# One shared PSUM ring in place of two, long products emptied a slot later, query scores first

## The chip, the cores and the metric

The kernel runs on one core of a Trainium2 chip. The metric is device time in microseconds (us), the median of several executions; lower is better. Engines: PE (TensorE: matmuls), DVE (VectorE), ACT (ScalarE), POOL (GpSimd), and SP, whose queue issues the DMAs. Each engine runs its own instructions in program order and waits for others at semaphores.

## The reference

Input x is 8 sequences of 512 tokens of width 256; a context of the same shape is shared by two layers. Each layer is cross-attention (16 heads of 16) and a feed-forward block of 1024 hidden units. Layer 0's block is routed: each token keeps 4 of 16 groups of 64 hidden units.

```
x = x + L0_xattn(layernorm(x), ctx, ctx, mask)     # softmax(q k^T / 4) v, 16 heads
x = x + L0_ffn(layernorm(x))                       # router top-4 of 16 blocks, relu
x = x + L1_xattn(layernorm(x), ctx, ctx)
x = x + L1_ffn(layernorm(x))                       # gelu
```

Everything is fp32 at the borders. The mask of these inputs keeps every pair.

## The kernel before

**Work units.** A *run* is one sequence in one layer: 16 runs, r = 0 to 15. A run has 4 *groups* of 4 heads, so there are 64 groups. The program is written as *steps* t of 8 *slots* s; one group enters per step. Four steps, 32 slots, are one run's *cycle*. This text numbers a slot by its place in the cycle, 0 to 31: 8 * (t mod 4) + s.

**A slot.** In every slot PE makes two 128x512 *query scores* (`query_scores`, L514; queries on partitions, only for the row maxima) and two *key scores* (`key_scores`, L530; keys on partitions, of the group two steps back). DVE takes the maxima of the first (`maxima`, L838), ACT the exponentials of the second (`exponential`, L733). In odd slots PE then multiplies a quarter group of exponentials by V (`times_v`, L543, the "pv").

**What is laid into the slots.** Once a step, in slot s = 1, the maxima are turned (`max_rows`, "m"). Once a cycle: the tokens are turned ("x", slots 8 and 12), V is projected ("v", slots 10 and 14), q and k are projected ("p", slots 16, 20, 24, 28), attention's output is projected ("o", slots 2 and 6), and for layer 0's feed-forward block tokens are turned ("y", slots 17 and 19), router logits made ("l", 23) and turned ("t", 25), and penalties turned ("n", 29). The block's two products run in *pieces*: the first product of a chunk of 128 hidden units ("h") has 3 pieces, the second has 4 (one for each 128 tokens); `place_pieces` (L109) lays 1 to 3 pieces into each slot. Layer 1's feed-forward block comes after all attention, in a tail.

**PSUM.** There are 8 banks of 128x512 fp32. Before: a query ring `ps_q` of 4 banks (queries, v, o, t) that DVE empties, a key ring `ps_k` of 3 (keys, m, x, p, y, l, n) that ACT empties, and `ps_o` for pv. While a feed-forward block runs (steps 11 to 44, and the tail: *narrow*) two banks of `ps_q` hold the second product's sums (`ps_y`) and the last of `ps_k` holds the first product (`ps_h`), so each ring has two banks. Outside (*wide*) they have 4 and 3. A product takes the next bank of its ring and waits until the one that used it last is emptied (`key_bank`, L499; `query_bank`, L507). ACT empties p in the slot of its product, DVE v and o too; h is emptied by ACT in the slot after its last piece, after that slot's two exponentials (L809 to L813).

**Others on the path.** POOL splits q and k and the hidden units into high and low parts (`parts`, `hidden_halves`); SP writes and reads scratch in HBM. DVE's `reciprocals` (L883) waits in slot 7 of every second step for a DMA of denominators.

Of the kernel before, what the change touches and what calls it, by code (L numbers as in the profile page):

```python
# [5 lines left out]
P = 128  # L6
# [10 lines left out]
DH = 16  # L17
# [17 lines left out]
def merged(nc, ins, out, B, S, D, FF):  # L35
# [20 lines left out]
    F_PARTS, S_PARTS = 3, 4  # L56
# [3 lines left out]
    F_STATS, F_TURN, F_START = 9, 10, 11  # L60
# [3 lines left out]
    NARROW = (F_START, TB * (B - 1) + F_START + 6)  # L64
# [30 lines left out]
    def pieces_of(r):  # L95

        for c in range(NC):
            yield from (("f", r, c, i) for i in range(F_PARTS))
            q, d = (r, c - 1) if c else (r - 1, NC - 1)
            yield from (("s" if q >= 0 else None, q, d, i) for i in range(S_PARTS))  # L100

    def pieces_in(u):

        p = u % 32
        if p in (2, 6, 10, 14, 16, 20, 24, 28):
            return 2
        return 3 if p % 2 == 0 else 1

    def place_pieces():  # L109
        placed, u = {}, 8 * F_START + 7  # L110
        stream = [x for r in range(B) for x in pieces_of(r)]
        stream += [("s", B - 1, NC - 1, i) for i in range(S_PARTS)]
        while stream:
            n = pieces_in(u)
            placed[u], stream = stream[:n], stream[n:]
            u += 1
        for r in range(B, RUNS):
            for c in range(NC):
                placed[8 * (TAIL + r - B) + c] = [("f", r, c, i) for i in range(F_PARTS)]
                if c or r > B:  # L120
                    q, d = (r, c - 1) if c else (r - 1, NC - 1)
                    placed[8 * (TAIL + r - B) + c] += [("s", q, d, i) for i in range(S_PARTS)]
        placed[8 * (TAIL + B)] = [("s", RUNS - 1, NC - 1, i) for i in range(S_PARTS)]
        return placed

    PIECES = place_pieces()
    F_DONE = {u: (x[1], x[2]) for u, xs in PIECES.items() for x in xs if x[0] == "f" and x[3] == F_PARTS - 1}
    Y_DONE = {u: x[1] for u, xs in PIECES.items() for x in xs if x[0] == "s" and x[2] == NC - 1 and x[3] == S_PARTS - 1}

# [3 lines left out]
    def key_turns():  # L133

        order = []
        for t in range(T_FIRST, T_LAST):
            for s in range(8):
                g, n0 = group_at(t, KS_LAG), len(order)
                if g is not None:
                    order += [("s", g, s // 2, 2 * (s % 2) + a) for a in range(2)]  # L140
                g = group_at(t, MR_LAG)
                if g is not None and s == 1:
                    order.append(("m", g))
                r = at_step(t, TURN)
                if r is not None and s in (0, 4):
                    order.append(("x", r, s // 4))
                for m in range(2):
                    r = at_step(t, PROJ + m)
                    if r is not None and s in (0, 4):
                        order.append(("p", r, m, s // 4))  # L150
                r = ffn_at(t, F_TURN, -1)
                if r is not None and s in (1, 3):
                    order.append(("y", r, s // 2))
                if r is not None and r < B and s == 7:
                    order.append(("l", r))
                r = ffn_at(t, F_TURN + 1, 0)
                if r is not None and r < B and s == 5:
                    order.append(("n", r))
                steps.extend([t] * (len(order) - n0))
        return {key: n for n, key in enumerate(order)}  # L160

    def query_turns():

        order = []
        for t in range(T_FIRST, T_LAST):
            for s in range(8):
                g, n0 = group_at(t, SM_LAG), len(order)
                if g is not None:
                    order += [("s", g, s // 2, s % 2, a) for a in range(2)]
                r = at_step(t, VAL)  # L170
                if r is not None and s in (2, 6):
                    order.append(("v", r, s // 4))
                r = at_step(t, OUT)
                if r is not None and s in (2, 6):
                    order.append(("o", r, s // 4))
                r = ffn_at(t, F_TURN + 1, 0)
                if r is not None and r < B and s == 1:
                    order.append(("t", r))
                steps.extend([t] * (len(order) - n0))
        return {key: n for n, key in enumerate(order)}  # L180

    def bank_plan(steps, wide):

        bank, before, last, at = [], [], {}, 0
        for n, t in enumerate(steps):
            at = (at + 1) % (2 if narrow(t) else wide)
            bank.append(at)
            before.append(last.get(at))
            last[at] = n
        return bank, before  # L190

    def spare_turns(steps, bank):


        early = [n for n, t in enumerate(steps) if bank[n] >= 2 and t < NARROW[0]]
        late = [n for n, t in enumerate(steps) if bank[n] >= 2 and t >= NARROW[1]]
        return early[-1], late[0], late[-1]

    steps = []
    KTURN = key_turns()  # L200
    KBANK, KBEFORE = bank_plan(steps, 3)
    K_EARLY, K_BACK, K_LATE = spare_turns(steps, KBANK)
    steps = []
    QTURN = query_turns()
    QBANK, QBEFORE = bank_plan(steps, 4)
    Q_EARLY, Q_BACK, Q_LATE = spare_turns(steps, QBANK)

# [4 lines left out]
    XTURN = [KTURN["x" if kind == "a" else "y", r, 1] for _, (kind, r) in XSEQ]  # L212

    with ExitStack() as ctx:
# [72 lines left out]
        ps_q = ctx.enter_context(nc.psum_tensor("ps_q", [P, 4, S], F32))  # L287
        ps_k = ctx.enter_context(nc.psum_tensor("ps_k", [P, 3, S], F32))
        ps_o = ctx.enter_context(nc.psum_tensor("ps_o", [P, S], F32))
        ps_y = ps_q[:, 2:4, :].rearrange("p r (t d) -> p r t d", t=2)  # L290
        ps_h = ps_k[:, 2, :]
# [15 lines left out]
        hfilled, h32d, hhi, hlo = sem("hfilled"), sem("h32d"), sem("hhi"), sem("hlo")  # L307
# [18 lines left out]
        def _(sp):  # L326
# [5 lines left out]
            def load_c(r):  # L332
                if r > 0:
                    sp.wait_ge(kfilled, KTURN["p", r - 1, 1, 1] + 1)
                    sp.wait_ge(qfilled, QTURN["v", r - 1, 1] + 1)
                b = r % B
                sp.dma_start(cT[:, :, :], ctxT[:, :, b * S:(b + 1) * S]).then_inc(c_in, 16)

            def load_wqk(l):
                if l > 0:  # L340
                    sp.wait_ge(kfilled, KTURN["p", B - 1, 1, 1] + 1)
                sp.dma_start(wq[:, :, :], ins["wq"][l].rearrange("(k p) c -> p k c", p=P)).then_inc(wqk_in, 16)
                sp.dma_start(wk[:, :, :], ins["wk"][l].rearrange("(k p) c -> p k c", p=P)).then_inc(wqk_in, 16)
# [823 lines left out]
```

## Time and profile before

| | |
|---|---|
| median of 3 runs | 1504.82 us (1503.98 to 1507.1) |
| profiled execution | 1517.68 us, span 1515.6 us |
| PE busy | 1316.0 us (87%) |
| DVE, ACT, POOL busy | 56%, 53%, 39% |
| mean granted TensorE clock | 0.969 |

```profile
PE   2889988898888988889888898898989998999998
ACT  1266555555555555545555454566657667544443
DVE  3877756465464654646546464576667776143432
PEclk8799989999999999999999999999989999899999
```

Each digit is a tenth of the busy share in one of 40 equal slices, in the last line the granted clock in tenths. Narrow steps are slices 6 to 25 or so, the second wide stretch 26 to 33, the tail 34 to 39.

### The profile page before, as it was taken

The page shows a single profiled execution, that of the slowest core. Times are in us where ns is not written, and L with a number is a line of the kernel's source. Part 1 is how long each engine was busy: PE and PEld are TensorE (multiplying, and loading weights), DVE is VectorE, ACT ScalarE, POOL GpSimd, SP SyncE. Part 2 cuts the span into 40 slices and gives each one's busy share as a digit, 9 for nine tenths or more (in the row PEclk, how much of TensorE's full clock was granted, in tenths as well). Part 3 has the DMA queues.
Part 4 walks back from the last instruction along what each step waited for, and adds up shares of the span by engine and source line. Part 5 has one row for each costly group of instructions (what it writes and reads, how often), then busy time and mean ns, then how long its engine had stood idle before and what let it go on. Part 6 is the DMA issues. An engine that isn't in the chain of part 4 may idle for free.

```text
span 1515.6 us, 22339 instructions
## 1 busy us (share of the span) xinstructions
PE 1316.0 (87%) x7607; PEld 636.8 (42%) x7670; DVE 848.5 (56%) x1601; ACT 797.5 (53%) x1490; POOL 592.1 (39%) x707
## 2 busy tenths in 40 slices
PE   2889988898888988889888898898989998999998
PEld 1322324444444444444444444432232322588887
DVE  3877756465464654646546464576667776143432
ACT  1266555555555555545555454566657667544443
POOL 6444533534435344443444432334242211443430
PEclk8799989999999999999999999999989999899999
DMA  5344432142221313214122141325344341010000
GB/s 150 95 113 121 116 91 51 57 92 64 77 51 57 92 52 80 65 54 91 53 76 58 43 91 54 89 78 124 96 109 108 91 113 38 29 43 15 15 28 29
DMA packets 107250, 111.62 MB, mean 74 GB/s; under 512 B 19840, under 2 KB 86144, under 8 KB 107136
## 3 DMA queue, kind: packets, MB, share of 16 engines
q1 hardware_dynamic: 107136, 110.16, 28.1%
q8 instruction: 64, 1.05, 0.3%
q14 instruction: 50, 0.41, 0.1%
HBM read 63.21 MB, written 46.66 MB: 72 GB/s over the span
## 4 chain that ended last, share of the span: by engine, by line
PE 70%; ACT 8%; DMA 6%; DVE 5%; issue 5%; POOL 3%; SPq 2%; ACTq 0%; DVEq 0%; POOLq 0%
PE ps_o L551 14%; PE ps_q L660 12%; PE ps_k L644 12%; PE ps_k L537 9%; PE ps_k L578 7%; ACT probs L738 6%; PE ps_q L589 5%; PE ps_q L522 4%; PE ps_q L601 3%; DVE nmax L844 3%; DMA oscr<-oraw 2%; PE ps_k L566 2%; DMA stack<-img 2%; DMA img<-qhl 1%; DVE hT L891 1%
## 5 line engine op out<-in xcount | busy, mean ns | idle before, releaser
L844 DVE TENSOR_REDUCE nmax<-ps_q 128x1 bf16<-128x512 f32 x1024 | 652.9, 686 | 398.1 <-PE ps_q L522 396.1
L738 ACT ACTIVATE probs<-ps_k 128x512 f32<-128x512 f32 x1024 | 552.9, 598 | 433.7 <-PE ps_k L537 433.7
L551 PE MATMUL ps_o<-probs,v_sb 128*32 128x512 f32 x2048 | 277.7, 614 | 6.0 <-ACT oraw L774 3.6
L522 PE MATMUL ps_q<-stack 48*128 48x512 f16 x1024 | 225.1, 388 | 37.5 <-DVE nmax L844 19.8
L537 PE MATMUL ps_k<-stack 49*128 49x512 f16 x1024 | 230.5, 390 | 25.0 <-ACT probs L738 17.2
L660 PE MATMUL ps_q<-w,hT 128*128 128x256 f32 x1536 | 239.0, 294 | 9.4 <-DVE hT L891 7.4
L644 PE MATMUL ps_k<-xnTf,w 128*128 128x512 f32 x768 | 234.7, 428 | 0.0
L660 PEld LDWEIGHTS ps_q<-w,hT 128*128 128x128 f32 x1536 | 203.1, 188 | 48.6 <-issue 28.0
L537 PEld LDWEIGHTS ps_k<-stack 49*128 49x128 f16 x1024 | 56.2, 93 | 333.3 <-ACT probs L738 152.0
L644 PEld LDWEIGHTS ps_k<-xnTf,w 128*128 128x128 f32 x768 | 133.8, 189 | 57.6 <-issue 38.8
L780 ACT ACTIVATE h<-ps_k,b 128x512 f32<-128x512 f32 x128 | 88.3, 690 | 100.6 <-PE ps_k L644 83.4
L1055 POOL CAST qhl<-q 128x512 f16<-128x512 f32 x64 | 39.0, 610 | 260.3 <-ACT q L768 245.3
L891 DVE TENSOR_TENSOR hT<-h,hT 128x512 fp32r<-128x512 f32 x64 | 56.8, 887 | 135.7 <-ACT hT L785 135.7
L768 ACT ACTIVATE q<-ps_k,bqk 128x512 f32<-128x512 f32 x64 | 44.0, 688 | 102.0 <-PE ps_k L578 87.0
L1079 POOL CAST hT<-h 128x512 fp32r<-128x512 f32 x64 | 39.0, 610 | 131.4 <-ACT h L780 131.4
L1021 POOL TENSOR_SCALAR rstd<-mv 128x4 f32<-128x4 f32 x32 | 7.7, 242 | 202.0 <-DVE mv L881 201.9
L589 PE MATMUL ps_q<-wv,cT 128*128 128x256 f32 x256 | 72.8, 434 | 15.0 <-DVE nmax L844 14.6
L522 PEld LDWEIGHTS ps_q<-stack 48*128 48x128 f16 x1024 | 60.1, 95 | 61.3 <-DVE nmax L844 33.3
L1064 POOL TENSOR_TENSOR oT<-num,rbc 128x512 f32<-128x512 f32 x32 | 40.9, 1278 | 108.9 <-DMA num<-oscr 108.9
L1081 POOL TENSOR_TENSOR hT<-h,hT 128x512 fp32r<-128x512 f32 x64 | 81.4, 1272 | 5.2
L601 PE MATMUL ps_q<-wo,oT 128*128 128x256 f32 x256 | 62.9, 389 | 16.9 <-DVE nmax L844 16.2
L1057 POOL TENSOR_TENSOR qhl<-q,qhl 128x512 f16<-128x512 f32 x64 | 74.0, 1157 | 5.1
(81 smaller groups left out, 1068.6 us busy)
## 6 DMA issues: line engine op xcount, KB each, us to landing
img<-qhl SPq DMA_DIRECT2D x192, 128.0 KB
stack<-img SPq DMA_DIRECT2D x64, 384.0 KB, 6.0
oscr<-oraw SPq DMA_DIRECT2D x64, 256.0 KB, 6.0
cT<-in_ctx SPq DMA_DIRECT2D x16, 512.0 KB, 3.8
rbc<-rscr SPq DMA_DIRECT2D x32, 256.0 KB
num<-oscr SPq DMA_DIRECT2D x32, 256.0 KB
x_sb<-in_x SPq DMA_DIRECT2D x8, 512.0 KB, 4.8
wraw<-in_L_ffn_w SPq DMA_DIRECT2D x32, 128.0 KB, 2.3
```

The lines of the kernel that those rows point to most:

```text
L522: last = pe.matmul(out_ap, stack[rows, q, qt * P:(qt + 1) * P], stack[rows, k, :], start=True, stop=not masked)
L537: last = pe.matmul(out_ap, stack[rows, k, kt * P:(kt + 1) * P], stack[rows, q, :], start=True, stop=not masked)
L551: last = pe.matmul(ps_o[32 * j:32 * (j + 1), :], v_sb[:, r % 2, kt * H + (g % TB) * G + j, :], probs[:, n % 3, j, :], start=(kt == 0), sto ...
L578: last = pe.matmul(bank, (wq, wk)[kind][:, k, m * P:(m + 1) * P], xnT[:, k, :] if kind == 0 else cT[:, k, :], start=(k == 0), stop=(k == K ...
L589: last = pe.matmul(bank[:, tt * D:(tt + 1) * D], cT[:, k, at], wv[:, k, :], start=(k == 0), stop=(k == KT - 1))
L601: last = pe.matmul(bank[:, tt * D:(tt + 1) * D], oT[:, k, at], wo[:, k, :], start=(k == 0), stop=(k == KT - 1))
L644: last = pe.matmul(ps_h, w1[:, a, k, c * P:(c + 1) * P], xnTf[:, r % 2, b, k, :], start=(part == 0 and k == 0), stop=(r >= B and part == 2 ...
L660: last = pe.matmul(ps_y[:, tt // 2, tt % 2, :], hT[:, c % 2, a, tt * P:(tt + 1) * P], w2[:, b, c, :], start=(c == 0 and m == 0 and tt % 2 ...
L738: act.activation(probs[:, e % 3, j, :], ps_k[:, KBANK[n], :], ACT.Exp, scale=1.0 / DH**0.5).then_inc(kdrained, 1)
L780: act.activation(h32[:, :], ps_h, ACT.Relu if r < B else ACT.Gelu, bias=b1[:, layer_of(r), c:c + 1]).then_inc(h32d, 1)
L844: dve.tensor_reduce(nmax[:, g % 2, c:c + 1], ps_q[:, QBANK[n], :], AX_X, ALU.max).then_inc(qdrained, 1)
L1081: pool.tensor_tensor(hT[:, c % 2, 1, :], h32[:, :], hT[:, c % 2, 0, :].bitcast(F32), ALU.subtract).then_inc(hlo, 1)
```

## The change

Three things. (1) One ring `ps` of 7 banks, 5 while narrow, takes queries, keys and every other product, the first product of the feed-forward block among them; `ps_y` keeps two banks. (2) The first product of a chunk runs whole in one slot (`F_SLOTS`), the second product's quarters are laid out by `place_second`, one of them ahead of the slot's other products. (3) p, l and h (ACT) and v and o (DVE) are emptied one slot after their product, behind that slot's exponentials or maxima; PE makes a slot's queries before its keys. POOL takes p's result one slot later (s in (1, 5) in place of (0, 4)).

```diff
-    F_STATS, F_TURN, F_START = 9, 10, 11
+    F_STATS, F_TURN, F_START = 9, 10, 12
+    F_SLOTS = (0, 4, 8, 12, 18, 22, 26, 30)
-    NARROW = (F_START, TB * (B - 1) + F_START + 6)
+    NARROW = (F_START, TB * (B - 1) + F_START + 5)
+    RING, RING_WIDE = 5, 7
...
+    def place_second():
+        placed, u = {}, 0
+        for r in range(RUNS):
             for c in range(NC):
+                if r < B:
+                    u = max(u, first_slot(r, c) + 3)
+                if r < B and c == 0 and r > 0:
+                    u = max(u, done + 2)
+                for tt in range(TB):
+                    if r >= B:
+                        u = first_slot(r, c) + 1
+                    else:
+                        while len(placed.get(u, ())) >= (0 if u % 32 in F_SLOTS else 1 if u % 2 == 0 else 2):
+                            u += 1
+                    placed.setdefault(u, []).append((r, c, tt))
...
+    def slot_turns(t, s):
+        g = group_at(t, SM_LAG)
+        if g is not None:
+            yield from ((("s", g, s // 2, s % 2, a), "dve", 0) for a in range(2))
+        g = group_at(t, KS_LAG)
+        if g is not None:
+            yield from ((("e", g, s // 2, 2 * (s % 2) + a), "act", 0) for a in range(2))
...
+            yield ("m", g), "act", 0
...
+                yield ("p", r, m, s // 4), "act", 1
...
+            yield ("o", r, s // 4), "dve", 1
...
+        if 8 * t + s in F_AT:
+            yield ("h", *F_AT[8 * t + s]), "act", 1
+    def turn_tables():
...
+                    at = (at + 1) % (RING if narrow(t) else RING_WIDE)
+                    bank[key], before[key] = at, last.get(at)
+                    last[at] = key
+                scores = [x for x in turns if x[0][0] in "es"]
+                others = [x for x in turns if x[0][0] not in "es" and not x[2]]
+                for key, eng, _ in scores + late + others:
+                    drained[eng][key] = len(drained[eng])
+                late = [x for x in turns if x[2]]
...
+            def bank_of(key):
+                if key == Y_BACK:
                     pe.wait_ge(yout, 2 * B)
+                if BEFORE[key] is not None:
+                    emptied(BEFORE[key])
+                return ps[:, BANK[key], :]
...
             def step(t, masked):
                 for s in range(8):
+                    g = group_at(t, SM_LAG)
+                    if g is not None:
+                        query_scores(g, s // 2, s % 2, masked and g < NG // 2)
                     g = group_at(t, KS_LAG)
                     if g is not None:
                         key_scores(g, s // 2, s % 2, masked and g < NG // 2)
-                    g = group_at(t, SM_LAG)
-                    if g is not None:
-                        query_scores(g, s // 2, s % 2, masked and g < NG // 2)
+                    seconds = S_AT.get(8 * t + s, [])
+                    lead = 1 if t < TAIL else 0
+                    for r, c, tt in seconds[:lead]:
+                        second_product(r, c, tt)
...
-                    for kind, r, c, part in PIECES.get(8 * t + s, ()):
-                        if kind == "f":
-                            first_product(r, c, part)
-                        elif kind == "s":
-                            second_product(r, c, part)
+                    if 8 * t + s in F_AT:
+                        first_product(*F_AT[8 * t + s])
+                    for r, c, tt in seconds[lead:]:
+                        second_product(r, c, tt)
                     if pv_at(t, s) is not None:
                         times_v(*pv_at(t, s))
...
-                    if 8 * t + s - 1 in F_DONE:
-                        hidden(*F_DONE[8 * t + s - 1])
+                    u = 8 * t + s - 1
+                    for m in range(2):
+                        r = at_step(u // 8, PROJ + m)
+                        if r is not None and u % 8 in (0, 4):
+                            projected(r, m, u % 8 // 4)
+                    r = ffn_at(u // 8, F_TURN, -1)
+                    if r is not None and r < B and u % 8 == 7:
+                        logit_rows(r)
+                    if u in F_AT:
+                        hidden(*F_AT[u])
                     g = group_at(t, MR_LAG)
                     if g is not None and s == 1:
                         max_rows(g)
...
                     r = at_step(t, OUT)
-                    if r is not None and s in (2, 6):
+                    if r is not None and s in (3, 7):
                         outputs(r, s // 4)
```

The hunk before the last is ACT's program, with the two exponentials of the slot ahead of it; the last is DVE's, behind the slot's maxima (`values` moves in the same way).

## Rows read from the trace of the kernel before

**Rows 1.** Page, part 1: engine, busy us, share of the span, instructions.

```profile
PE 1316.0 (87%) x7607; PEld 636.8 (42%) x7670; DVE 848.5 (56%) x1601; ACT 797.5 (53%) x1490; POOL 592.1 (39%) x707
```

**Rows 2.** PE's waits, 186 to 985 us: who waited for whom: us, times, longest.

```profile
PE ps_k L558 <- ACT probs L738: 18.4, 33, 0.6
PE ps_k L578 <- ACT probs L738: 17.1, 34, 0.6
PE ps_q L601 <- DVE nmax L844: 15.3, 17, 1.4
PE ps_k L566 <- ACT probs L738: 15.0, 31, 0.6
PE ps_q L589 <- DVE nmax L844: 13.2, 16, 0.9
PE ps_k L610 <- POOL xnTf L1072: 12.9, 8, 1.6
PE ps_k L624 <- ACT probs L738: 3.9, 7, 0.6
```

**Rows 3.** Timeline, slot 1: start us, us, engine line, op [idle before <-releaser].

```profile
700.23 0.39 PE L537 MATMUL ps_k<-stack 49*128 49x512 f16 x2
700.66 1.08 ACT L738 ACTIVATE probs<-ps_k 128x512 f32<-128x512 f32 x2 [1.17 <-PE ps_k L537]
701.40 0.22 PE L558 MATMUL ps_k<-identb,nmax 128*16 128x128 bf16 x1 [0.56 <-ACT probs L738]
701.63 0.69 ACT L780 ACTIVATE h<-ps_k,b 128x512 f32<-128x512 f32 x1
```

**Rows 4.** Timeline, slot 2 and the ends of slots 2 and 4.

```profile
703.09 0.39 PE L537 MATMUL ps_k<-stack 49*128 49x512 f16 x2
703.32 0.38 PE L522 MATMUL ps_q<-stack 48*128 48x512 f16 x2
703.73 1.29 DVE L844 TENSOR_REDUCE nmax<-ps_q 128x1 bf16<-128x512 f32 x2 [1.23 <-PE ps_q L522]
704.57 1.97 PE L601 MATMUL ps_q<-wo,oT 128*128 128x256 f32 x8 [0.88 <-DVE nmax L844]
706.19 1.05 PE L660 MATMUL ps_q<-w,hT 128*128 128x256 f32 x6
707.17 0.39 PE L537 MATMUL ps_k<-stack 49*128 49x512 f16 x2
...
710.99 0.70 PE L660 MATMUL ps_q<-w,hT 128*128 128x256 f32 x3
711.63 0.39 PE L537 MATMUL ps_k<-stack 49*128 49x512 f16 x2
```

**Rows 5.** Timeline of PE, wide: slots 18 and 19, then slot 21.

```profile
1142.92 0.39 PE L537 MATMUL ps_k<-stack 49*128 49x512 f16 x2
...
1145.01 1.07 PE L551 MATMUL ps_o<-probs,v_sb 128*32 128x512 f32 x8 [0.41 <-issue]
1146.01 0.39 PE L537 MATMUL ps_k<-stack 49*128 49x512 f16 x2
...
1148.46 0.39 PE L537 MATMUL ps_k<-stack 49*128 49x512 f16 x2
...
1148.99 1.06 PE L551 MATMUL ps_o<-probs,v_sb 128*32 128x512 f32 x8
1149.99 0.39 PE L537 MATMUL ps_k<-stack 49*128 49x512 f16 x2
```

**Rows 6.** Timeline, wide, slots 7 to 10: DVE, then PE.

```profile
1123.02 0.35 DVE L886 RECIPROCAL rec<-den 128x32 f32<-128x32 f32 x1 [6.99 <-DMA den<-oscr]
...
1123.98 1.20 PE L522 MATMUL ps_q<-stack 48*128 48x512 f16 x2 [4.88 <-DVE nmax L844]
```

**Rows 7.** Windows: length; busy us of PE, PEld, DVE, ACT, POOL; granted clock; DMA.

```profile
206.00:210.00 4.00, 3.03 (x22) 0.90 (x21) 1.49 (x3) 1.91 (x4) 2.92 (x3) 0.93 0.02 5
210.00:214.00 4.00, 3.74 (x16) 0.54 (x12) 3.31 (x16) 2.56 (x5) 0.01 (x1) 0.50 0.87 158
765.00:769.00 4.00, 2.37 (x16) 0.98 (x14) 1.55 (x3) 1.47 (x3) 3.92 (x4) 1.00 0.17 56
```

More of the change, by code:

```diff
@@ new lines, in turn_tables @@
+    def turn_tables():
+        filled, drained = {"act": {}, "dve": {}}, {"act": {}, "dve": {}}
+        bank, before, last, at, late = {}, {}, {}, 0, []
+        for t in range(T_FIRST, T_LAST + 1):
+            for s in range(8):
+                turns = list(slot_turns(t, s)) if t < T_LAST else []
+                for key, eng, _ in turns:
+                    filled[eng][key] = len(filled[eng])
+                    at = (at + 1) % (RING if narrow(t) else RING_WIDE)
[6 more added lines that the diff above has]
+                late = [x for x in turns if x[2]]
+        return filled, drained, bank, before
@@ L136, in key_turns, with spare_turns @@
+    FILLED, DRAINED, BANK, BEFORE = turn_tables()
+    KF, QF, KD, QD = FILLED["act"], FILLED["dve"], DRAINED["act"], DRAINED["dve"]
+    def spare_turns():
+        before_first, after, before_last = {}, None, {}
         for t in range(T_FIRST, T_LAST):
             for s in range(8):
-                g, n0 = group_at(t, KS_LAG), len(order)
-                if g is not None:
-                    order += [("s", g, s // 2, 2 * (s % 2) + a) for a in range(2)]
-                g = group_at(t, MR_LAG)
@@ L142, in key_turns @@
[L142 to L170, printed above, removed]
-                if r is not None and s in (2, 6):
[L172 to L206, printed above, removed]
+                for key, _, _ in slot_turns(t, s):
+                    if BANK[key] >= RING and t < NARROW[0]:
+                        before_first[BANK[key]] = key
+                    if BANK[key] >= RING and t >= NARROW[1]:
+                        after = after or key
+                        before_last[BANK[key]] = key
@@ L211, in merged @@
     XI = {key: i for i, (_, key) in enumerate(XSEQ)}
-    XTURN = [KTURN["x" if kind == "a" else "y", r, 1] for _, (kind, r) in XSEQ]
+    XTURN = [KF["x" if kind == "a" else "y", r, 1] for _, (kind, r) in XSEQ]
     with ExitStack() as ctx:
@@ L562, in turn @@
                 pe.wait_ge(xnd, TB * XI[kind, r] + 2 * half_ + 2)
-                bank = key_bank(KTURN[key, r, half_])
+                bank = bank_of((key, r, half_))
                 for tt in range(2):
@@ L657, in second_product @@
                     if n % (NC * B) == 0:
-                        pe.wait_ge(qdrained, (Q_LATE if r else Q_EARLY) + 1)
+                        for key in Y_BEFORE_LAST if r else Y_BEFORE_FIRST:
+                            emptied(key)
                 for m, (a, b) in enumerate(((0, 0), (0, 1), (1, 0))):
@@ L819, in _ @@
                         turned_x(r, s // 4)
-                    for m in range(2):
-                        r = at_step(t, PROJ + m)
-                        if r is not None and s in (0, 4):
-                            projected(r, m, s // 4)
                     r = ffn_at(t, F_TURN, -1)
@@ L826, in _ @@
                         turned_xf(r, s // 2)
-                    if r is not None and r < B and s == 7:
-                        logit_rows(r)
                     r = ffn_at(t, F_TURN + 1, 0)
```

275 lines of the change are left out of this document (125 added, 150 removed).

## The prediction

> **What bounds the kernel now.** I read the share of busy time first: PE 87%, the next engine 56% [rows 1]. PE sets the time, and what can be won is in its idle time, so the second view is PE's waits, narrowed to the narrow stretch, where nearly all the named ones lie. There 33 + 34 + 17 + 31 + 16 + 8 + 7 = 146 waits make 18.4 + 17.1 + 15.3 + 15.0 + 13.2 + 12.9 + 3.9 = 95.8 us, and all but the 8 of L610 are for a bank of a two-bank ring [rows 2]. The third view, the timeline of single slots, shows how one comes about: m takes the bank of the slot's first key score and starts at 701.40 - 700.23 = 1.17 after the slot's start [rows 3]; o takes that of its first query and starts after 1.48 [rows 4]. An instruction that nothing holds starts 0.53 after the slot's start (pv, 1148.46 to 1148.99) [rows 5]. So the waits cost 0.64 and 0.95; the listed idle times, 0.56 and 0.88, are some 0.08 shorter, as they count from the scores' modelled end. With 146 x 0.08 = 12 the waits are worth 108 us of the 1515.6 us span.
>
> **Work.** Matmuls, exponentials, maxima and evacuations are the same in number and shape. Only waits change, so I count those that go and those that come, in 8 narrow cycles, some 6.5 wide ones, and the tail.
>
> **What goes.** In the ring of five a fifth product of a slot takes the bank used five turns back, the last key of the slot before, long emptied. All the waits of [rows 2] go where the turn before in that bank is a score: bounds 0 and 108 us. I take all 108, L610 included (it comes under a longer wait, below).
>
> **What comes, narrow.** Writing the ring out by hand for a cycle: slot 0 gives its queries, keys and h banks 2, 3, 4, 0, 1; slot 1 gives its four scores 2, 3, 4, 0, and m bank 1, which is h's. A small product that follows a long one in the next slot always meets its bank, five turns on, and the long one is now emptied late: ACT's program has the two exponentials of slot 1 ahead of h, and m behind it. The small ones so placed are m in slots 1 and 9 (behind h), m in 17 and 25 (behind p), y in 19 and l in 23 (behind h), p in 24 (behind l), n in 29 (behind p): 8 a cycle.
>
> When is that bank free? ACT's first exponential starts 0.43 after the keys (700.23 to 700.66), h 0.97 later (701.63), and lasts 0.69 [rows 3]; PE starts some 0.14 after an end (the first exponential, one of two issued 0.97 / 2 apart in 1.08 in all, ends near 701.26, m starts at 701.40). The keys now start 0.23 after the queries (703.09 to 703.32, the order turned round) [rows 4]. Sum: 0.23 + 0.43 + 0.97 + 0.69 + 0.14 = 2.46 after the slot's start. Six of the eight come behind a leading second product, which costs 0.34 (two with the way to the scores 0.98, one 0.64) [rows 4]; PE reaches them at 0.53 + 0.34 = 0.87 and waits 1.59. The two others (19, 24) are reached at 0.53 and wait 1.93. A cycle: 6 x 1.59 + 2 x 1.93 = 13.4 us. Behind PE's wait are that slot's other second product and pv, and all later scores; ACT and DVE idle with it, so nothing runs beside it.
>
> Smaller waits come too: o in slot 2 is emptied by DVE in slot 3 (two maxima from 0.41, 1.29, then an evacuation that I take as long as h's, 0.69, then 0.15: 2.54 [rows 3, 4]), and slot 4's first query, in its bank, comes after some 2.1: about 0.5; the x and h of slots 8 and 12 need the slot's own first query emptied: about 0.35 each; the rest is below 0.2 each. I take 2 us a cycle, bounds 0 and 4. Narrow in all: 8 x (13.4 + 2) = 123 us come, 108 go: +15 (bounds -1 to +31).
>
> The leading second product also puts one more change of the array's shape into the six slots. The rows price a change at 0.98 - 2 x 0.34 = 0.30 on the way to the scores [rows 4]; I take nothing, as PE would stand waiting for ACT then. With that cover gone it is 8 x 6 x 0.3 = 14 us. The Trainium skill's "TensorEngine Tiling (Array Packing)", Key Properties, says that changing the tiling mode drains the engine; by that rule alone those 14 us come on top, by the rows' order of events they lie inside the wait.
>
> **What comes, wide.** Seven banks are less than two slots here. A plain odd slot lasts 1.53 (1148.46 to 1149.99) [rows 5]; a long product of the slot before is emptied in it only by 2.46 (ACT) or 2.54 (DVE), and the ring written out shows that the slot after meets that bank at its second, third or first turn. So it waits about 2.5 - 1.53 - 0.15 = 0.8 at 8 places a cycle (4 p, 2 o, 2 v), where banks were free before. Some waits for ACT go in exchange, so I take 0.4 net for six of them. For the p's of slots 16 and 24 more hangs on it: in slot 18 a query and both keys stand behind the wait, ACT's exponentials and the copy of the finished sums behind these, and pv behind the copy. Slots 18 and 19 take 3.09 now (1142.92 to 1146.01, pv at 1145.01) [rows 5]; I get keys at 1.03, copy ready at 1.03 + 0.43 + 0.97 + 0.59 + 0.14 = 3.16 (the copy taken as about an exponential), pv's 1.0: 4.16, so +1.07, twice. A cycle: 2.1 + 2.4 = 4.5, of which o's 0.8 is partly hidden behind DVE's wait for denominators [rows 6]; I take 3.7. Times 6.5: 24 us (bounds 0, if DVE is behind anyway, and 8 x 0.8 x 6.5 = 42).
>
> DVE's wait for denominators (6.99 us; PE then stood 4.88) [rows 6] stays, but PE gets less far: it stopped at slot 10's first query, now at slot 9's first key, which takes the bank of slot 8's query. m, pv and two keys, some 1.5 us, come after the wait. There are 6 such waits, two of them short: +7 (0 to 9). Step 11 was narrow and is wide now: -2 to -3.
>
> **Tail.** Order and work stay; h turns through five banks where one sufficed. Nothing, bounds -5 to +5.
>
> **Sum.** 15 + 24 + 7 - 2 = +44 us on the profiled execution's 1517.7 (span 1515.6 and 2.1 around it). It lies 12.9 above the median of 1504.8, so I add the difference to the median: 1549 us, 2.9% slower. The terms' bounds give -8 to +85.
>
> **The rivals.**
> *A. The waits go and little comes.* If ACT gets to the long products before PE asks for their bank, the eight waits fall to those of today's kind. It decides at 0.87 after the slot's start: h must be empty by then, so it must be taken ahead of the exponentials. For it: h is filled before the slot begins, and ACT stands idle 1.17 us before the exponentials [rows 3]. Against: ACT works in program order and stands at them. Price: 108 less 16 for the smaller waits, wide as it is: about 1430 to 1450; with the wide cost gone too, 1410.
> *B. Places are swapped only.* The narrow terms as above or a little less, but wide DVE sets the pace and hides the late banks: 1505 to 1525. For it: DVE's wait for denominators already covers some wide slots. Against: PE stands at no bank in slot 21 now [rows 5].
> *C. The clock falls.* At 206 to 210 us PE was busy 3.03 of 4 us with short waits only, and the next 4 us were granted 0.50, the lower level; at 765 to 769, with 2.37 busy, the clock stayed at 1.00 [rows 7]. The new waits are about three times as long. A fall here costs what 210 to 214 lost, some 2 us of work in 4, and may last twice that; one or two a cycle in 14 cycles add 30 to 60 us: 1575 to 1610. The Trainium skill's "TensorE: Matmul & The Clock Gate", section "A second HAM failure mode: psum-queue depth-cycling", tells of a kernel that cycled through PSUM banks, idled briefly between groups and lost throughput to a clock that went down and up; the first pair of rows agrees, the last does not.
>
> **How the numbers follow.** Forecast (1525 to 1570) 0.47, A 0.20, B 0.18 (0.07 of it within 0.2%), C 0.15. About 0.2% is what a measurement of this kernel tells from no change. Faster: A, 0.20, and a little of B's low end, 0.21; same 0.07; slower 0.72. The likeliest case's own range is 1525 to 1570. The range that holds 8 in 10 reaches down into B and A's edge and up into C: 1485 to 1585.
>
> **What would show it.** PE's waits in the changed kernel: m, y, l, p and n waiting for h, p or l of ACT, 8 a cycle, 1.5 to 1.9 us each, 64 in all and near 107 us; the waits of [rows 2] for exponentials and maxima gone from m, o, v and x; slots 18 and 26 with queries waiting for the projected rows in the wide stretch; a granted clock near 1.00 in the narrow stretch. Wrong if ACT's h starts before the slot's exponentials, if the eight waits are below 1 us, if wide steps keep their length, or if the clock drops in narrow steps.

## The result, and the profile after

The changed kernel takes 1562.66 us (median of 4 runs, 1552.73 to 1572.27) against 1505.96 for the kernel before beside it: ratio 1.0349, 95% interval 1.0305 to 1.0393, 3.5% slower. The profiled execution took 1572.27 us with a span of 1570.2, 54.6 more than the span before; it is the slowest of the four, whose clocks differ (last section), so the clock's part below is on the high side. The forecast was 1549, range 1485 to 1585. The sum of the forecast and the sum of the trace are made of different parts, though, so the stages come first.

Page of the changed kernel, busy time and the 40 slices:

```profile
PE 1347.3 (86%) x7614; PEld 645.6 (41%) x7670; DVE 845.9 (54%) x1601; ACT 795.4 (51%) x1490; POOL 594.3 (38%) x707
...
PE   3878889789897988989889889988778988999998
...
DVE  3866755454463554535535444577566777343342
ACT  1266654445444454445544444556556566744443
...
PEclk8799989999999999999989999999899999999999
```

PE is busy 31.3 us longer than in [rows 1], with the same matmuls; the row of the granted clock, whose digits are means over 39 us, hardly shows why (an 8 at slice 23, counted from 0, inside the narrow steps). To see where, both executions are cut at the same instructions: the turned maxima ("m") of steps 1 to 64 are counted, and the cuts lie at the 12th, 44th, 45th and 64th. Windows of the kernel before; columns as in [rows 7] (window: length, then busy us and instructions of PE, PEld, DVE, ACT, POOL, granted clock, DMA share, GB/s):

```profile
0.00:229.05 229.05, 179.44 (x877) 57.67 (x879) 147.56 (x272) 109.83 (x213) 105.20 (x139) 0.87 0.44 113
229.05:978.59 749.54, 651.89 (x3830) 318.51 (x3893) 397.52 (x800) 381.60 (x717) 319.87 (x364) 1.00 0.26 67
978.59:996.67 18.08, 14.63 (x85) 5.48 (x86) 13.61 (x29) 9.20 (x19) 6.01 (x8) 1.00 0.36 61
996.67:1276.59 279.92, 250.14 (x1468) 76.74 (x1468) 207.70 (x355) 185.35 (x367) 75.50 (x98) 0.96 0.39 99
1276.59:1515.60 239.01, 219.91 (x1349) 178.43 (x1349) 82.12 (x148) 111.50 (x178) 85.52 (x98) 0.97 0.08 26
```

The same windows of the changed kernel:

```profile
0.00:231.76 231.76, 172.36 (x878) 56.71 (x880) 148.65 (x274) 110.21 (x214) 105.53 (x140) 0.89 0.43 112
231.76:1020.79 789.03, 691.29 (x3827) 322.44 (x3882) 394.60 (x798) 379.84 (x714) 320.65 (x364) 0.95 0.25 64
1020.79:1040.33 19.54, 17.39 (x95) 7.66 (x94) 13.72 (x28) 9.21 (x20) 6.02 (x8) 0.91 0.30 57
1040.33:1340.86 300.53, 253.22 (x1469) 81.22 (x1468) 206.97 (x355) 184.40 (x365) 75.52 (x98) 0.94 0.36 93
1340.86:1570.20 229.34, 213.02 (x1351) 177.54 (x1349) 81.94 (x149) 111.76 (x181) 86.57 (x99) 0.99 0.08 28
```

Length less PE's busy time is PE's idle time. By stage, after minus before:

| stage | length | PE idle | PE busy | forecast |
|---|---|---|---|---|
| start to step 12 (wide) | +2.7 | +9.8 | -7.1 | with the other wide stages |
| narrow | +39.5 | +0.1 | +39.4 | +15 |
| step 44, the last narrow one | +1.5 | -1.3 | +2.8 | with the narrow stretch |
| second wide stretch | +20.6 | +17.5 | +3.1 | all wide: 24 + 7 - 2 = +29 |
| tail | -9.7 | -2.8 | -6.9 | 0 |
| sum | +54.6 | +23.3 | +31.3 | +44 |

The forecast was a sum of idle time alone. Of the measured difference 23.3 us are idle time; the larger part is PE working longer on the same matmuls, and that is the granted clock: 1.00 to 0.95 in the narrow stretch.

PE's waits of the changed kernel, 232 to 1021 us, columns as in [rows 2]:

```profile
PE ps L551 <- ACT q L755: 20.7, 16, 1.3
PE ps L551 <- ACT h L767: 19.4, 15, 1.3
PE ps L559 <- ACT h L767: 12.9, 7, 1.8
PE ps L571 <- ACT xn L777: 12.0, 7, 1.7
PE ps L603 <- ACT h L767: 9.1, 7, 1.3
PE ps L617 <- ACT q L755: 9.0, 7, 1.3
...
PE ps L515 <- DVE x_sb L846: 1.5, 7, 0.2
```

All the waits of [rows 2] for exponentials and maxima are gone from m, v, o and x; in their place stand m (L551), y (L559), p (L571), l (L603) and n (L617), each waiting for h, p or l (the copy to xn) of ACT: 59 waits, 83.1 us. With m's first one, 1.8 us at the stretch's very start and outside this list, they are 60 and 85 us, where the forecast wrote out 64. The slot of [rows 3] is now:

```profile
749.92 0.39 PE L515 MATMUL ps<-stack 48*128 48x512 f16 x2 [0.16 <-issue]
...
750.45 0.62 PE L647 MATMUL ps<-w,hT 128*128 128x256 f32 x3
750.56 1.08 ACT L728 ACTIVATE probs<-ps 128x512 f32<-128x512 f32 x2 [1.43 <-PE ps L530]
751.53 0.69 ACT L767 ACTIVATE h<-ps,b 128x512 f32<-128x512 f32 x1
...
752.37 0.22 PE L551 MATMUL ps<-identb,nmax 128*16 128x128 bf16 x1 [1.29 <-ACT h L767]
```

m starts 752.37 - 749.92 = 2.45 after the slot's start; forecast 2.46. And this is what comes behind such a wait at other places, PE alone:

```profile
702.97 0.22 PE L551 MATMUL ps<-identb,nmax 128*16 128x128 bf16 x1 [1.29 <-ACT q L755]
...
704.01 1.79 PE L544 MATMUL ps_o<-probs,v_sb 128*32 128x512 f32 x8
705.74 0.61 PE L515 MATMUL ps<-stack 48*128 48x512 f16 x2
```

```profile
702.00:704.00 2.00, 1.03 (x8) 0.82 (x8) 0.46 (x2) 1.09 (x3) 1.03 (x2) 1.00 0.00 0
704.00:706.00 2.00, 2.00 (x11) 0.29 (x12) 0.00 (x0) 0.00 (x0) 0.74 (x1) 0.55 0.01 2
```

The eight pv matmuls take 1.79 in place of the 1.06 of [rows 5], a pair of scores 0.61 in place of 0.39, and the clock granted to these 2 us is 0.55, near the lower of its two levels, 1.2 GHz.

### The profile page after: what moved, and what is told of

Its sections match the earlier page's. It is cut to its first block and busy times, and to the rows that moved or that the text cites. A ratio compares the mean times of both kernels' runs of the same rounds, so it can differ in the third digit from the quotient of the medians.

```text
span 1570.2 us, 22345 instructions
## 1 busy us (share of the span) xinstructions
PE 1347.3 (86%) x7614; PEld 645.6 (41%) x7670; DVE 845.9 (54%) x1601; ACT 795.4 (51%) x1490; POOL 594.3 (38%) x707
## 5 line engine op out<-in xcount | busy, mean ns | idle before, releaser
L830 DVE TENSOR_REDUCE nmax<-ps 128x1 bf16<-128x512 f32 x1024 | 654.5, 686 | 535.3 <-PE ps L515 532.2
L728 ACT ACTIVATE probs<-ps 128x512 f32<-128x512 f32 x1024 | 551.7, 598 | 580.9 <-PE ps L530 580.4
L544 PE MATMUL ps_o<-probs,v_sb 128*32 128x512 f32 x2048 | 292.4, 643 | 16.0 <-ACT oraw L761 9.8
L530 PE MATMUL ps<-stack 49*128 49x512 f16 x1024 | 221.4, 394 | 41.8 <-DVE nmax L830 22.1
L647 PE MATMUL ps<-w,hT 128*128 128x256 f32 x1536 | 244.7, 294 | 10.6 <-DVE hT L875 6.0
L515 PE MATMUL ps<-stack 48*128 48x512 f16 x1024 | 217.1, 402 | 39.0 <-DMA stack<-img 16.6
L647 PEld LDWEIGHTS ps<-w,hT 128*128 128x128 f32 x1536 | 202.2, 189 | 91.9 <-issue 70.3
L631 PE MATMUL ps<-xnTf,w 128*128 128x512 f32 x768 | 213.8, 415 | 2.0 <-POOL xnTf L1056 1.8
L631 PEld LDWEIGHTS ps<-xnTf,w 128*128 128x128 f32 x768 | 139.0, 194 | 54.8 <-issue 24.8
L767 ACT ACTIVATE h<-ps,b 128x512 f32<-128x512 f32 x128 | 88.3, 690 | 98.3 <-PE ps L631 85.7
L571 PE MATMUL ps<-xnT,wq 128*128 128x512 f32 x128 | 65.9, 639 | 13.5 <-ACT xn L777 12.0
L1018 POOL TENSOR_SCALAR xn<-x_sb,rstd 128x256 f32<-128x256 f32 x128 | 73.0, 584 | 5.5 <-issue 5.3
L544 PEld LDWEIGHTS ps_o<-probs,v_sb 128*32 128x32 f32 x2048 | 41.8, 109 | 68.7 <-ACT probs L728 27.1
```

The source lines that it names most:

```text
L515: last = pe.matmul(out_ap, stack[rows, q, qt * P:(qt + 1) * P], stack[rows, k, :], start=True, stop=not masked)
L530: last = pe.matmul(out_ap, stack[rows, k, kt * P:(kt + 1) * P], stack[rows, q, :], start=True, stop=not masked)
L544: last = pe.matmul(ps_o[32 * j:32 * (j + 1), :], v_sb[:, r % 2, kt * H + (g % TB) * G + j, :], probs[:, n % 3, j, :], start=(kt == 0), sto ...
L631: last = pe.matmul(bank, w1[:, a, k, c * P:(c + 1) * P], xnTf[:, r % 2, b, k, :], start=(m == 0), stop=(r >= B and m == 5))
L647: last = pe.matmul(ps_y[:, tt // 2, tt % 2, :], hT[:, c % 2, a, tt * P:(tt + 1) * P], w2[:, b, c, :], start=(c == 0 and m == 0 and tt % 2 ...
L728: act.activation(probs[:, e % 3, j, :], ps[:, BANK["e", g, kt, j], :], ACT.Exp, scale=1.0 / DH**0.5).then_inc(kdrained, 1)
```

## The experiments

Times are medians, with the ratio to the kernel before on the same chip. Each edit is against the changed kernel unless it says otherwise.

### ScalarE empties late products ahead of the exponentials

```diff
                 for s in range(8):
...
-                    g = group_at(t, KS_LAG)
-                    if g is not None:
-                        for a in range(2):
-                            exponential(g, s // 2, 2 * (s % 2) + a)
                     u = 8 * t + s - 1
...
                     if u in F_AT:
                         hidden(*F_AT[u])
+                    g = group_at(t, KS_LAG)
+                    if g is not None:
+                        for a in range(2):
+                            exponential(g, s // 2, 2 * (s % 2) + a)
```

The table of turns (`turn_tables`) is put in the same order, here and in the edits like this one below.

> The changed kernel, but ACT empties p, l and h ahead of the next slot's two exponentials. Theory L (small products stand at a long product's bank, which ACT empties behind two exponentials): the wait of 1.29 us idle at m, l and n and 1.7 to 1.8 at y and p (62 waits, 83 us in the changed kernel's profile) shrinks to under 0.3 each, the granted clock in the narrow stretch goes back from 0.96 towards 1.00, and the wide stretch gains at the four p's: 1430 to 1475 us, faster than the kernel before. Rival W (the loss is from the first product run whole and one ring shared by two emptying engines): the waits move to the keys, as exponentials start 0.2 us or more later, and the time stays at 1540 to 1570. Rival O (the loss is from queries being made before keys): within 10 us of 1563.

Measured: 1428.21 us, ratio 0.9463 (0.9432 to 0.9493), 134 us less than the changed kernel and just below L's range. The narrow stretch, in the columns of the windows above, as in all such lines below:

```profile
218.96:888.83 669.87, 653.88 (x3827) 312.93 (x3882) 394.51 (x801) 375.38 (x716) 320.63 (x364) 1.00 0.29 76
```

Idle time there falls from 97.7 to 16.0 us and busy time from 691.3 to 653.9, with the clock back at 1.00. So the late place of ScalarE's copies behind the exponentials is the cause of both. The second wide stretch shortens from 300.5 to 288.7.

### A small product skips the long product's bank

```diff
                     at = (at + 1) % (RING if narrow(t) else RING_WIDE)
+                    if key[0] not in "se" and any(last.get(at) == x[0] for x in late):
+                        at = (at + 1) % (RING if narrow(t) else RING_WIDE)
```

> The changed kernel, ACT's and DVE's orders untouched, but a small product (m, y, l, n, and p behind l) that would get the bank of the long product of the slot before takes the next bank of the ring, which the slot's own first query used. Theory L: what matters is which bank, not ACT's order, so the waits fall from 1.29 (1.8) us idle to 0.1 to 0.5, now behind DVE's first maximum: 1455 to 1500 us. If ACT's late emptying costs by itself (by delaying POOL's split and so the second products, or the exponentials): 1530 to 1570. Rival O: within 10 us of 1563.

Measured: 1467.7 us, ratio 0.9711 (0.9675 to 0.9747). Narrow stretch, then second wide stretch:

```profile
231.41:924.77 693.36, 658.88 (x3828) 314.17 (x3883) 395.25 (x800) 374.38 (x716) 320.94 (x364) 1.00 0.28 73
...
942.77:1244.10 301.33, 254.59 (x1468) 82.52 (x1467) 206.87 (x355) 184.37 (x365) 75.59 (x98) 0.94 0.36 92
```

ScalarE is as late as in the changed kernel; only the bank that PE asks for is another. That alone takes idle 97.7 to 34.5 and the clock to 1.00: the cost is the meeting in one bank, as the forecast had it. The wide stretch stays at 301, so its cost is not the small products' but the scores', which reach banks emptied late.

### Key scores first again

```diff
                 for s in range(8):
-                    g = group_at(t, SM_LAG)
-                    if g is not None:
-                        query_scores(g, s // 2, s % 2, masked and g < NG // 2)
                     g = group_at(t, KS_LAG)
                     if g is not None:
                         key_scores(g, s // 2, s % 2, masked and g < NG // 2)
+                    g = group_at(t, SM_LAG)
+                    if g is not None:
+                        query_scores(g, s // 2, s % 2, masked and g < NG // 2)
```

> The changed kernel with the old order in a slot: two keys, then two queries. Theory L: ACT starts 0.23 us sooner, so each of the 64 waits for a late bank is 0.23 shorter, 15 us in all, and DVE's late banks come 0.23 later: 1540 to 1565. Rival O (queries first is what costs): 1500 to 1525.

Measured: 1508.59 us, ratio 0.9993 (0.9974 to 1.0012), outside theory L and inside its rival's range. An m and the narrow stretch of this kernel:

```profile
700.14 0.22 PE L551 MATMUL ps<-identb,nmax 128*16 128x128 bf16 x1 [1.07 <-ACT h L767]
```

```profile
225.68:975.98 750.30, 660.72 (x3827) 313.39 (x3883) 393.17 (x798) 380.02 (x715) 320.78 (x364) 1.00 0.26 67
```

The waits shrink by 1.29 - 1.07 = 0.22, as L said. Of the 38.7 us by which the narrow stretch is shorter, 8.2 are idle time and 30.6 busy time, which goes with the clock at 1.00. Neither theory had the rest, 25 us outside the narrow stretch; most of it is in the second wide stretch, 16.7 us shorter than the changed kernel's (6.4 idle, 10.3 busy):

```profile
994.24:1278.07 283.83, 242.95 (x1468) 78.40 (x1468) 206.27 (x355) 184.57 (x365) 75.23 (x98) 0.97 0.38 98
```

For the clock of the narrow stretch two readings were left: the length of the wait brings it down, or the order of the scores does.

### The waits made longer again, with key scores first

Against the kernel with key scores first; `spare` is read by nobody:

```diff
+                    held = [at_step(u // 8, PROJ + m) is not None and u % 8 in (0, 4) for m in range(2)]
+                    held += [u in F_AT, ffn_at(u // 8, F_TURN, -1) is not None and u % 8 == 7]
+                    if NARROW[0] <= t < NARROW[1] and any(held):
+                        act.copy(spare[:, :], spread[:, 0:96])
```

> The changed kernel with the key scores first, as in the run before (1508.6 us, granted clock of the narrow stretch 1.00), and with a copy of 96 columns of a constant (some 0.23 us by the shorter ScalarE rows, 16x128 in 0.26 us) put on ScalarE ahead of each long product that it empties late in a narrow slot, so that TensorE's wait on the bank, 1.07 us with the keys first, is about 1.29 us again as with the queries first. Theory G (the length of the wait brings the clock down): the granted clock of the narrow stretch falls to 0.94 to 0.96, and of 1508.6 us 64 waits x 0.22 = 14 us and the clock's some 27 us come back: 1540 to 1560 us. Rival O (the order of the scores itself, not the wait's length, brings the clock down): the clock stays at 1.00 and only the 14 us come: 1518 to 1528 us. Between 1528 and 1540 the clock falls at some of the places.

Measured: 1540.44 us, ratio 1.0223 (1.0177 to 1.027). PE's waits over the whole span, for m (L552 here), then the narrow stretch:

```profile
PE ps L552 <- ACT h L768: 20.5, 16, 1.8
```

```profile
225.51:1005.32 779.81, 679.84 (x3827) 318.20 (x3882) 393.12 (x797) 397.79 (x817) 320.62 (x364) 0.97 0.25 65
```

Against key scores first the narrow stretch grows by 29.5: 10.4 idle, which is the pad itself, and 19.1 busy, which is the clock. The order of the scores is the same in both, so longer waits bring the clock down (theory G). The time is at the lower edge of G's range, as the second wide stretch, without pads, keeps what the order gave there (284.0 us). The clock is at 0.97, not 0.94 to 0.96: the waits of m, l and n are 1.26 on average here and 1.30 in the changed kernel.

### No leading second product

```diff
-                    lead = 1 if t < TAIL else 0
+                    lead = 0
```

> The changed kernel without the one product of the feed-forward's second half that runs ahead of each slot's late part (the lead is 0, the product runs later in the same slot). TensorE comes to the long product's bank some 0.34 us sooner, the bank is emptied at the same time. Theory L (the wait ends when ScalarE or VectorE has emptied the bank, behind the exponentials): the wait grows by what no longer stands ahead of it, in some 48 places 0.34 us, 16 us, idle some 1.63 us in place of 1.29, and the clock falls more often: 1575 to 1610 us, granted clock of the narrow stretch 0.90 to 0.95. Rival N (what runs ahead doesn't matter, since the product runs in the same slot and fills another hole): 1555 to 1570 us.

Measured: 1621.31 us, ratio 1.0705 (1.0648 to 1.0763). PE's waits over the whole span, for m, then the narrow stretch:

```profile
PE ps L551 <- ACT q L755: 29.5, 16, 1.8
```

```profile
229.87:1074.52 844.65, 722.21 (x3824) 338.08 (x3879) 393.86 (x797) 379.40 (x713) 320.66 (x364) 0.91 0.23 60
```

L in direction, above its range: the waits grow by 0.54, not 0.34, since a listed wait counts from the modelled end of the leading product, and the narrow stretch gains 24.7 us idle and 30.9 busy on the changed kernel.

### VectorE alone empties first, and both engines do

```diff
                 for s in range(8):
...
-                    g = group_at(t, SM_LAG)
-                    if g is not None:
-                        for a in range(2):
-                            maxima(g, s // 2, s % 2, a)
                     r = at_step(t, VAL)
                     if r is not None and s in (3, 7):
                         values(r, s // 4)
                     r = at_step(t, OUT)
                     if r is not None and s in (3, 7):
                         outputs(r, s // 4)
+                    g = group_at(t, SM_LAG)
+                    if g is not None:
+                        for a in range(2):
+                            maxima(g, s // 2, s % 2, a)
```

> The changed kernel with VectorE alone emptying its late products (values, outputs) ahead of the next slot's maxima; ScalarE still empties its own behind the exponentials. Theory L: the 85 us of waits stand on ScalarE's products, VectorE's are reached with the bank nearly empty, so that only what both ahead gave over ScalarE alone (10.7 us) comes: 1545 to 1557 us, narrow clock still 0.94 to 0.96. Rival D (VectorE's late products hold the ring as much as ScalarE's): under 1520 us.

Measured: 1547.99 us, ratio 1.0256 (1.0236 to 1.0276), as L. The narrow stretch:

```profile
223.02:1000.17 777.15, 680.91 (x3828) 316.51 (x3883) 394.50 (x798) 379.82 (x714) 320.66 (x364) 0.97 0.25 65
```

The narrow idle time is 96.2, as good as unchanged; what is shorter there is busy time, 10.4 us. The clock is 0.97, above what was expected, though the waits for ScalarE are as long as in the changed kernel. That this is the edit's doing is not shown: the changed kernel's own executions, with one program, lie at clocks of 0.947 to 0.959, and this one's at 0.954 to 0.959. The second wide stretch gives 300.5 - 294.4 = 6.1.

With this edit and ScalarE's together:

> The changed kernel with the late emptying undone on both engines: ACT takes p, l and h ahead of the exponentials, DVE takes v and o ahead of the maxima. Theory L: as with ACT alone, and the first score of slots 4, 8, 12 and 16 and the keys of the wide stretch no longer wait for v and o (0.2 to 0.8 us at four places a run, 14 runs): 10 to 25 us less than with ACT alone, 1410 to 1460. Rival (DVE's maxima set the pace, so that evacuations ahead of them delay the maxima and the scores behind these): 0 to 15 us more than with ACT alone. Rival W: 1540 to 1570.

Measured: 1417.48 us, ratio 0.939 (0.9357 to 0.9422), 10.7 less than with ScalarE alone. Idle in the narrow stretch is 667.77 - 653.21 = 14.6, and the second wide stretch is 284.4.

### Both engines empty first, key scores first

> Both engines empty the late products ahead of the next slot's scores (1417.5 us), and the key scores come first. Theory L: no late bank is left to wait for, so the order of the scores is worth little: 0 to 10 us less, from the exponentials that can start 0.23 us sooner, 1405 to 1418 us. Rival V (with the queries second, VectorE's maxima come 0.23 us later and hold the next product of the ring): 1420 to 1440 us.

> The fastest version so far a second time, beside the two others: 1404 to 1413 us, granted clock of the narrow stretch 1.00.

Measured: 1407.23 us, ratio 0.9327 (0.9298 to 0.9356), and 1412.34, 0.9338 (0.9319 to 0.9357): the fastest version, 6.7% faster than the kernel before and 10% faster than the changed one. It keeps the shared ring and the new layout of the feed-forward's products and leaves out the new order of the scores and the place behind them in which the late products were emptied; they are still emptied one slot later. Its narrow stretch is below.

### The same without the leading second product

> The fastest version so far (1407.2 us) without the leading second product (lead 0). With the late products emptied first there is no wait on their banks that a leading product could fill, so the forecast's term for the additional change of the array's shape, 8 cycles x 6 slots x 0.30 = 14 us, then taken at nothing because it lay inside the wait, stands open. Theory S (each leading product costs a change of shape of about 0.3): 8 to 15 us less, 1392 to 1400 us. Rival N (the change of shape is hidden by weight loads or by the small product's own waits): 1404 to 1411 us. Rival V (without the leading product, the small products reach banks and operands too early and wait): 1412 to 1425 us.

Measured: 1421.45 us, ratio 0.9398 (0.9376 to 0.942), 9.1 more than its partner's 1412.34: rival V. Narrow stretch with the leading product, then, without it, the waits for m in the narrow stretch and the stretch itself:

```profile
217.43:887.61 670.18, 661.47 (x3882) 311.91 (x3883) 394.08 (x800) 375.86 (x717) 321.45 (x364) 1.00 0.29 76
```

```profile
PE ps L551 <- ACT h L767: 5.3, 16, 0.3
```

```profile
216.45:896.02 679.57, 655.95 (x3879) 313.35 (x3880) 395.72 (x799) 375.98 (x717) 320.66 (x364) 1.00 0.29 75
```

With 3882 and 3879 matmuls recorded, the busy times compare: busy time falls by 5.5 us and idle time grows by 14.9. So the leading product may cost something, in busy time 5.5 / 48 = 0.11 for each of the 48 places that the forecast counted and not the 0.30 that it put as a bound; what it costs in idle time can't be told from what it covers, and it covers more. The Trainium skill's "TensorEngine Tiling (Array Packing)", Key Properties, says that a change of tiling mode drains the engine; these 5.5 us agree in sign, but the removal moves the products too, so they are no price of a drain by itself.

### The tail with two banks for its keys

Against the fastest version:

```diff
-                    at = (at + 1) % (RING if narrow(t) else RING_WIDE)
-                    bank[key], before[key] = at, last.get(at)
-                    last[at] = key
+                    if t >= NG and key[0] == "h":
+                        n = 2
+                    elif t >= NG:
+                        n = at = (at + 1) % 2
+                    else:
+                        n = at = (at + 1) % (RING if narrow(t) else RING_WIDE)
+                    bank[key], before[key] = n, last.get(n)
+                    last[n] = key
```

> The fastest version so far (late products emptied first, key scores first, 1407.2 us; its tail from the 64th turned maxima to the end lasts 228.4), with one thing put back as it was before the change: in the tail (from step 64 on) keys and turned products go round two banks and the feed-forward's first product has a bank of its own. Theory T (the tail, forecast unchanged, lost 9.7 us because the two banks held the keys of steps 64 and 65 and the clock fell there): the tail lasts 234 to 239 us again, the granted clock of its first 30 us falls from about 1.0 to 0.8 or 0.9, and the time is 6 to 11 us above that of the same kernel without it. Rival W (the two banks cost their waits alone, 4.2 us in 8 places of the kernel before, and the clock fell for what came ahead of the tail): 3 to 4.5 us. Rival H (the gain lay in the first product's five banks in the layer-1 feed-forward): the first 30 us don't change, the rest of the tail grows.

Measured: 1423.82 us (1419.0 to 1430.33), ratio 0.9428 (0.9397 to 0.946), 11.5 above its partner. In the profiled executions, 6.8 us apart, the tail takes 1416.9 - 1181.01 = 235.9 against 1410.1 - 1181.41 = 228.7, so 7.2 more. The waits and the first 30 us of it:

```profile
PE ps L535 <- ACT probs L733: 3.4, 5, 0.7
PE ps L599 <- ACT probs L733: 1.5, 2, 0.8
```

```profile
1181.01:1211.00 29.99, 22.61 (x127) 8.49 (x127) 4.42 (x17) 19.42 (x36) 14.59 (x20) 1.00 0.11 37
```

The clock stays at 1.00 in this execution: rival W in kind, larger in size (7.1 us of waits in 12 places, of which 2.4 belong to o, which had a ring of its own before). In the kernel before, the first 30 us of the tail were granted 0.80, in the changed one 0.94. So of the tail's 9.7 us the waits at two banks explain some 4.7, and the rest is the clock. Theory T is not excluded by that: the profiled execution was the shortest of four, and the three others have mean clocks of 0.964 to 0.973 over the whole span (0.976 here, 0.971 to 0.974 for the four of the partner) and are 3 to 11 us longer. Whether two banks bring the clock down in some executions, and what brought it down before, is open.

## Why the prediction was right and wrong

**The waits of [rows 2] go.** Right. The same layout without late banks has 14.6 us idle in the narrow stretch against 97.7: 83 less, where rival A's price was 108 - 16 = 92.

**Eight new waits a cycle.** Right in place, releaser and end (2.45 against 2.46). Idle as listed is 1.3 where the working said 1.59, as the list counts from the modelled end of the leading product, and 1.7 to 1.8 where it said 1.93: 60 waits make 85 us as listed, against 107 reckoned for 64 from the time at which PE gets there. The listed waits that went are the 95.8 of [rows 2], 91.3 in the stretch as cut here, reckoned as 108, so the exchange is close to even.

**Smaller waits, 2 us a cycle.** Mis-sized. o's bank holds up slot 4 by 0.2 (1.5 us in 7 places, listed above) in place of 0.5, and the waits of slots 8 and 12 don't show. Without these 16 us the narrow term is -1, which is the idle time's +0.1.

**The clock in the narrow stretch.** This is the step that failed. It was left out of the sum and put beside it as rival C, at 0.15. It came: of 128 quarter steps of the narrow stretch none was granted less than 0.85 in the kernel before, and 21 in the changed one, 2.6 a cycle. The 38.1 us that PE is busy longer than with both engines ahead make 1.8 for each, the "some 2 us" of C. C's price was right; what was missing is that waits of 1.3 do it at all, since [rows 7] showed one stretch with a fall and one without. The Trainium skill's "TensorE: Matmul & The Clock Gate", section "A second HAM failure mode: psum-queue depth-cycling", tells of a kernel that takes PSUM banks in turn, stands idle briefly between groups of matmuls and has a clock that goes down and up; the 21 falls agree, and two experiments that take the waits away (ScalarE first, another bank) have the stretch at 1.00.

**Wide.** Right within its bounds: +29 forecast, 2.7 + 20.6 = +23.3 measured, of it +27.3 idle and -4.0 busy. Waits of the changed kernel in the second wide stretch:

```profile
PE ps L530 <- DVE nmax L830: 15.5, 6, 6.3
PE ps_o L544 <- ACT oraw L761: 5.3, 5, 1.1
PE ps_o L544 <- ACT probs L728: 5.1, 5, 1.1
PE ps L530 <- DVE v_sb L837: 4.9, 10, 0.5
PE ps L530 <- DVE x_sb L846: 3.9, 8, 0.5
PE ps L530 <- ACT q L755: 3.5, 8, 0.4
PE ps L515 <- ACT q L755: 3.4, 8, 0.4
```

The late v, o and p hold the scores 34 times, 15.7 us, 0.46 each (forecast 0.8, or 0.4 net of the waits that go). Emptying first takes the stretch from 300.5 to 284.4 (both engines) and its idle time from 47.3 to 33.7, which shows this cause. The pv matmuls (L544) wait 10.4 us in 10 places, two a cycle as the forecast had it for the p's, where the kernel before has 4.3: 0.6 more each, and not 1.07. Key scores first shortens the stretch as much (283.8), by 6.4 us of idle time and by a higher clock; why the clock is higher there is open. The wait behind the denominators of [rows 6], first line, is 15.5 in 6 places where it was 11.4: +4.1, forecast up to +7 for all. Rival B, with this hidden by DVE, falls.

**Tail.** Wrong: 0 with bounds of 5 either way, measured -9.7. The step "h turns through five banks where one sufficed" looked at h. The keys of steps 64 and 65 had two banks and now have five; that part was in the diff.

**The sum.** 44 forecast, 54.6 measured. The smaller narrow waits (15 too much), the tail (10) and the wide stages (6, a clock at the start that is a little higher than before among it) were over-reckoned, and the narrow clock (38) was left out. The range held the result, and the total came near, because these errors offset one another in part, which is luck. Rival A decides where the forecast said it does: with h emptied ahead of the exponentials the time is 1428, and 1407 to 1417 with the wide cost gone too, against the 1430 to 1450 and 1410 given for it.

## What to carry to other kernels

When a ring of buffers is shared, write its turns out beside the order in which its users are emptied, and find who meets a late one; here a copy moved ahead of two exponentials, or one bank skipped, turned 3.5% slower into 3 to 5% faster. Price a wait of TensorE twice, as idle time and as what the granted clock loses behind it: in the narrow stretch the second was all of the difference. Where a sum leaves out a clock that one row has shown to fall after short waits, the rival that holds it deserves more than a small chance.

## What the runs showed of the hardware

The clock of the narrow stretch against the waits, from the same cuts in each kernel, some 3825 matmuls recorded in each (wait: mean listed idle of m, l and n on the long products; falls: quarter steps of 128 granted under 0.85):

| kernel | wait us | falls | clock | PE busy us |
|---|---|---|---|---|
| both engines first, key scores first | none | 0 | 1.00 | 652.5 |
| key scores first | 1.09 | 2 | 1.00 | 660.7 |
| key scores first, padded | 1.26 | 14 | 0.97 | 679.8 |
| VectorE first | 1.30 | 15 | 0.97 | 680.9 |
| changed kernel | 1.30 | 21 | 0.95 | 691.3 |
| no leading product | 1.84 | 47 | 0.91 | 722.2 |

Some 0.2 us more in each wait, 8 to 10 us of idle time in all, brought another 19 to 31 us by the clock (against key scores first, changed kernel and padded). Which waits bring a fall is not settled: with VectorE first they are as long as in the changed kernel and the falls 15 in place of 21, and in the changed kernel the falls move to other quarter steps from cycle to cycle though the program repeats. This also shows between runs: its four have spans of 1550.6, 1557.3, 1563.8 and 1570.2 at clocks of 0.959, 0.955, 0.951 and 0.947, so the spread of 1.3% goes with the clock. What the lower clock takes, (1 - clock) x span with PE taken as busy throughout, is 63.6 us in the shortest and 83.2 in the longest, an estimate whose difference is the spans' 19.6.
